# First expert layer computed transposed and gated in place in PSUM

**Profiler page.** One profiled execution on the slowest core, in us unless ns is written; L12 is line 12 of the kernel. 1 busy time (PEld: TensorE's weight loads), 2 busy tenths in 40 slices (PEclk: granted clock), 3 DMA queues, 4 the chain that ended last, 5 costly groups with the idle time before them and its releaser, 6 DMA issues.

```text
span 474.8 us, 15125 instructions
## 1 busy us (share of the span) xinstructions
PE 406.9 (86%) x4868; PEld 346.2 (73%) x4869; DVE 378.1 (80%) x1112; ACT 316.9 (67%) x792; POOL 273.3 (58%) x350
## 2 busy tenths in 40 slices
PE   0887899999999999999999999999787978889910
PEld 0555799898988989898989898898464555566600
DVE  4999979897889989898999888888777856667625
ACT  1676767686767777686768676776665667778810
POOL 4645824364838474656556483836558777666630
PEclk9999999999999999999999999999999999999965
DMA  7600479656657475756575565010322343222049
GB/s 200 244 0 3 156 244 336 215 174 192 181 173 213 146 239 155 223 180 199 167 233 182 186 180 173 22 46 24 80 70 68 124 130 89 73 74 78 30 117 315
DMA packets 43955, 70.45 MB, mean 148 GB/s; under 512 B 5066, under 2 KB 27229, under 8 KB 43796
## 3 DMA queue, kind: packets, MB, share of 16 engines
q1 hardware_dynamic: 34740, 54.00, 37.4%
q0 software_dynamic: 5776, 14.38, 9.0%
q10 hardware_dynamic: 3408, 1.70, 1.2%
HBM read 60.29 MB, written 10.82 MB: 150 GB/s over the span
## 4 chain that ended last, share of the span: by engine, by line
PE 62%; DVE 11%; issue 9%; DMA 7%; ACT 5%; POOL 4%; SPq 1%; POOLq 0%; DVEq 0%; ACTq 0%
PE bank L634 7%; PE bank L629 7%; PE bank L630 7%; PE bank L631 7%; PE o_ps L664 6%; PE o_ps L663 6%; PE o_ps L665 6%; PE bank L745 2%; POOL expert_rows L540 2%; PE bank L758 2%; DMA qk_hi<-expert_rows 2%; PE bank L747 2%; PE bank L746 2%; DMA adj_sb<-in_adj_dram 2%; DMA expert_rows<-adj_sb,y_idx 2%
## 5 line engine op out<-in xcount | busy, mean ns | idle before, releaser
L871 ACT ACTIVATE p_hi<-bank 128x512 f16<-128x512 f32 x169 | 100.9, 597 | 64.8 <-PE bank L634 62.8
L1030 DVE TENSOR_TENSOR p_lo<-bank,p_hi 128x512 f16<-128x512 f32 x169 | 116.2, 689 | 25.5 <-ACT bank L872 22.5
L663 PE MATMUL o_ps<-f_aug,p_hi 128*128 128x129 f16 x676 | 123.6, 219 | 0.5 <-DVE p_lo L1030 0.4
L664 PE MATMUL o_ps<-f_aug,p_hi 128*128 128x128 f16 x676 | 123.6, 220 | 0.0
L665 PE MATMUL o_ps<-f_aug,p_lo 128*128 128x129 f16 x676 | 123.1, 218 | 0.0
L872 ACT ACTIVATE bank<-bank 128x512 f32<-128x512 f32 x169 | 100.6, 595 | 0.0
L629 PE MATMUL bank<-qk_hi 128*128 (+1 forms) x338 | 91.9, 272 | 2.7 <-DVE mask L1023 2.7
L634 PE MATMUL bank<-id,mask 128*128 128x128 f16 x676 | 92.9, 219 | 0.0
L1023 DVE TENSOR_SCALAR mask<-adj_sb 128x512 f16<-128x512 int32 x169 | 89.8, 535 | 3.9 <-DMA adj_sb<-in_adj_dram 3.9
L631 PE MATMUL bank<-qk_hi,qk_lo 128*128 (+1 forms) x338 | 92.1, 272 | 0.0
L630 PE MATMUL bank<-qk_lo,qk_hi 128*128 (+1 forms) x338 | 92.0, 272 | 0.0
(11 more groups left out here) (191 smaller groups left out, 899.4 us busy)
## 6 DMA issues: line engine op xcount, KB each, us to landing
adj_sb<-in_adj_dram SPq DMA_DIRECT2D x24, 768.0 KB, 4.8
adj_sb<-in_adj_dram SPq DMA_DIRECT2D x12, 1024.0 KB
adj_sb<-in_adj_dram SPq DMA_DIRECT2D x12, 767.0 KB, 4.3
w_raw<-in_L_ffn_w_dram POOLq DMA_DIRECT2D x12, 512.0 KB, 4.4
adj_sb<-routed_rows SPq DMA_DIRECT2D x67, 65.0 KB
out_dram<-x_sb SPq DMA_DIRECT2D x5, 320.0 KB, 5.3
qk_hi<-expert_rows SPq DMA_DIRECT2D x4, 320.0 KB, 8.0
qk_lo<-expert_rows ACTq DMA_DIRECT2D x4, 320.0 KB, 8.7
```

The lines of the kernel that those rows point to most:

```text
L663: nc.tensor.matmul(o_ps[:, a, 0:D + 1], p_hi[:, b, at], f[:, 0:D + 1], start=first, stop=False)
L664: nc.tensor.matmul(o_ps[:, a, 0:D], p_hi[:, b, at], f[:, LO:LO + D], start=False, stop=False)
L871: nc.scalar.activation(p_hi[:, b, :], bank[b][:, :], ACT.Exp).then_inc(p_hi_done, 1)
L1030: nc.vector.tensor_tensor(p_lo[:, b, :], bank[b][:, :], p_hi[:, b, :], ALU.subtract).then_inc(p_lo_done, 1)
```

**Timings so far.**

| what | value |
|---|---|
| time, median of 3 runs | 476.37 us (474.69 to 477.21) |
| profiled execution: its time, its span | 476.52 us, 474.8 us |
| PE, DVE, ACT, POOL busy over the span | 86%, 80%, 67%, 58% |
| 360 to 380 us: PE, DVE, ACT, POOL busy | 17.44, 17.27, 12.36, 15.38 of 20 us |
| 420 to 440 us: PE, DVE, ACT, POOL busy | 17.84, 13.27, 15.29, 12.61 of 20 us |
| 460 to 475 us: PE, DVE | 0.00, 8.43 of 15 us |
| start of fp32 transposes at the head of three turns | 401.00, 413.80, 426.57 us |
| GpSimd scatter L540: 67 instructions, mean of one | 975 ns |
| granted TensorE clock, 300 to 450 us | 1.00 in every stretch |

**Reference program.**

```python
# x: (3327, 128); w1, w2: (16, 128, 256); w3: (16, 256, 128)
x = x + gnn(layernorm(x), adj, Wq, Wk)          # masked softmax attention
z = layernorm(x)
logits = z @ gate_w + gate_b                    # top 2 of 16, probabilities renormalised
h1 = einsum('bsd,edh->bseh', z, w1)
h2 = einsum('bsd,edh->bseh', z, w2)
hidden = silu(h1) * h2
expert_out = einsum('bseh,eho->bseo', hidden, w3)
x = x + einsum('bseo,bse->bso', expert_out, dispatch)
```

**Change tried.** The first layer is computed transposed: the weights are the stationary operand in four pieces of 128 columns and the transposed rows move, which gives [128 hidden x 128 rows] pieces in PSUM. The product with the Silu is written over the second half of the same PSUM bank, and the split into high and low reads it there. The fp32 transposes and their semaphore step are removed, and one slot has one of four PSUM banks throughout. For a slot, three matmuls of 512 columns with two different weight addresses become twelve of 128 columns with eight.

```diff
--- before.py
+++ after.py
@@ -175,7 +175,6 @@
         x_rows = adj_f[:, 0:8 * ROW].rearrange("p (b n) -> p b n", b=8)
         y_sb = adj_f[:, 2048:2048 + 8 * D].rearrange("p (b n) -> p b n", b=8)
         act_sb = adj_f[:, 3072:3072 + 4 * H].rearrange("p (b n) -> p b n", b=4)
-        hid_sb = adj_f[:, 4096:4096 + 4 * H].rearrange("p (b n) -> p b n", b=4)
         mask_flat = mask[:, :, :].rearrange("p a n -> p (a n)")
         xt_sb = mask_flat[:, 0:4 * CH].rearrange("p (b n) -> p b n", b=4)
         ht_hi = mask_flat[:, 1024:1024 + 4 * H].rearrange("p (b n) -> p b n", b=4)
@@ -741,22 +740,20 @@
                 if rows_first and at_least(i, 1):
                     transpose_rows(i, k8)
                 if at_least(i, 1) and before(i, SLOTS + 1):
-                    b4, b2 = (k8 - 1) % 4, (k8 - 1) % 2
-                    nc.tensor.matmul(bank[b2][:, :], xt_sb[:, b4, 0:P], w12_hi[:, bass.ds(expert, 1), :], start=True, stop=False)
-                    nc.tensor.matmul(bank[b2][:, :], xt_sb[:, b4, P:2 * P], w12_hi[:, bass.ds(expert, 1), :], start=False, stop=False)
-                    nc.tensor.matmul(bank[b2][:, :], xt_sb[:, b4, 0:P], w12_lo[:, bass.ds(expert, 1), :], start=False, stop=True).then_inc(h_ps, 1)
+                    b4 = (k8 - 1) % 4
+                    for q in range(2 * H // P):
+                        at = slice(q * P, (q + 1) * P)
+                        wh, wl = w12_hi[:, bass.ds(expert, 1), at], w12_lo[:, bass.ds(expert, 1), at]
+                        nc.tensor.matmul(bank[b4][:, at], wh, xt_sb[:, b4, 0:P], start=True, stop=False)
+                        nc.tensor.matmul(bank[b4][:, at], wh, xt_sb[:, b4, P:2 * P], start=False, stop=False)
+                        last = nc.tensor.matmul(bank[b4][:, at], wl, xt_sb[:, b4, 0:P], start=False, stop=True)
+                    last.then_inc(h_ps, 1)
                 if not rows_first and before(i, SLOTS):
                     transpose_rows(i, k8)
 
             def expert_out(i, k8, expert):
 
 
-                if at_least(i, 2) and before(i, SLOTS + 2):
-                    t, b4, b2 = i - 2, (k8 - 2) % 4, k8 % 2
-                    pe.wait_ge(hid_done, t + 1)
-                    for k in range(2):
-                        last = nc.tensor.transpose(bank[2 + b2][:, k * P:(k + 1) * P], hid_sb[:, b4, k * P:(k + 1) * P], id32[:, :])
-                    last.then_inc(ht_ps, 1)
                 if at_least(i, 3):
                     t, b4 = i - 3, (k8 - 3) % 4
                     pe.wait_ge(ht_lo_done, t + 1)
@@ -935,10 +932,10 @@
                     nc.scalar.copy(y_idx[:, k8:k8 + 1], x_rows[:, k8, D + 1:D + 2].bitcast(I32))
                     nc.scalar.copy(y_gate[:, k8:k8 + 1], x_rows[:, k8, D:D + 1]).then_inc(tail_done, 1)
                     act.wait_ge(h_ps, i + 1)
-                    nc.scalar.activation(act_sb[:, k8 % 4, :], bank[k8 % 2][:, 0:H], ACT.Silu).then_inc(act_done, 1)
+                    nc.scalar.activation(act_sb[:, k8 % 4, :], bank[k8 % 4][:, 0:H], ACT.Silu).then_inc(act_done, 1)
                 if at_least(i, 1) and before(i, SLOTS + 1):
-                    act.wait_ge(ht_ps, i)
-                    nc.scalar.copy(ht_hi[:, (k8 - 1) % 4, :], bank[2 + (k8 - 1) % 2][:, 0:H]).then_inc(ht_hi_done, 1)
+                    act.wait_ge(hid_done, i)
+                    nc.scalar.copy(ht_hi[:, (k8 - 1) % 4, :], bank[(k8 - 1) % 4][:, H:2 * H]).then_inc(ht_hi_done, 1)
                 if at_least(i, 2):
                     t, b = i - 2, (k8 - 2) % 4
                     act.wait_ge(y_ps, t + 1)
@@ -1323,11 +1320,11 @@
                 if at_least(i, 1) and before(i, SLOTS + 1):
                     b4 = (k8 - 1) % 4
                     dve.wait_ge(act_done, i)
-                    nc.vector.tensor_tensor(hid_sb[:, b4, :], act_sb[:, b4, :], bank[b4 % 2][:, H:2 * H], ALU.mult).then_inc(hid_done, 1)
+                    nc.vector.tensor_tensor(bank[b4][:, H:2 * H], act_sb[:, b4, :], bank[b4][:, H:2 * H], ALU.mult).then_inc(hid_done, 1)
                 if at_least(i, 2):
                     b4 = (k8 - 2) % 4
                     dve.wait_ge(ht_hi_done, i - 1)
-                    nc.vector.tensor_tensor(ht_lo[:, b4, :], bank[2 + b4 % 2][:, 0:H], ht_hi[:, b4, :], ALU.subtract).then_inc(ht_lo_done, 1)
+                    nc.vector.tensor_tensor(ht_lo[:, b4, :], bank[b4][:, H:2 * H], ht_hi[:, b4, :], ALU.subtract).then_inc(ht_lo_done, 1)
 
             def expert(i, k8):
                 copy_rows(i, k8)
```

**Outcome.** Run time went up by 3.6%.

The kernel after takes 493.64 us (median of 4 runs, 492.63 to 493.99) against 476.51 us before: a ratio of 1.0362 (95% interval 1.0336 to 1.0387). The profiled execution took 492.63 us with a span of 491.0 us, 16.2 us more than the span before.

The account below looks back on a forecast made before the run. The chain of row transposes, VectorE's copy and first layer bounds the loop. First layer 1 to 6 us more, heads 0.9 and end 0.6 us less: -0.5 to +4.5, put at +2.6, giving 479 us, range 473.5 to 485.

Parts of the forecast that it names:

- The copy stays, and with it the 0.75 us: Loop slot, row transposes to first layer: removing 0.23 us of fp32 transposes leaves the 0.75 us; TensorE only waits longer.
- Twelve matmuls cost 0.67 us, or 0.79 us after a stall: First layer in the loop, from 0.65 us; the second price favoured, slot 1.42 to 1.54 us, 1 to 6 us more.
- The heads of turns: At the four heads of turns the copy is long done, so the removed transposes are gained, 0.9 us in all.
- The first 27 slots: Slots where GpSimd's scatters and the routing set the pace, so no change was counted.
- the end: The last slot's shorter chain was to give about 0.6 us.
- The way to faster that was named: Loop: copy chain shortens too, slot falls to the scatter's 1.28 us, kernel 471 us; chance of over 0.5% faster 0.19.

**Why the prediction was wrong.**

The prediction was 479 us, 0.5% slower; the change made the kernel 3.6% slower, 493.6 us. The direction was right, and the size was outside the range of 473.5 to 485.

**The main cause.** The first layer's weights are picked by a register, and cutting it into four pieces raised the address changes in TensorE's instruction stream from two to eight a slot, between matmuls of 128 columns, where they show. Each change is one register instruction ahead of a matmul, in the same stream. The first layer went from 0.65 to 0.90 us and the slot from 1.40 to 1.64 us by it. With the same twelve matmuls at fixed addresses the kernel took 473.4 us instead of 493.6. With a register still, but two addresses a slot, it took 476.5 us. With the first layer of the old kernel merely cut into pieces, and nothing else of the change, it took 494.6 us. The slot of the loop was 1.34, 1.42 and 1.64 us with 4, 6 and 12 address changes in all, the w3 product's four among them: about 0.04 us for each on average. They are not alike: the first of a slot, which stands behind the wait on VectorE's copy, costs 0.08 us, and in the first layer the time shows ahead of each new piece (0.11 to 0.13 us from matmul to matmul) and not at the change inside it. That the time goes into the stream itself is also seen where the wait on the copy was taken away, by putting the row transposes ahead of the first layer of the slot before, and the kernel stayed at 493.2 us. The Trainium skill, "Perfetto Trace Analysis", section "Sequencer Loop", says that an engine's sequencer reads one instruction after another, pushes engine instructions into a queue and starts control instructions in its own microcode. The runs agree in kind; the section gives no duration for it, the 0.04 us is measured here.

**"The copy stays, and with it the 0.75 us": right.** The forecast was that the removed transposes lie in the shadow of VectorE's copy of the transposed rows, so that TensorE only waits longer. After the change the way from the row transposes to the first layer was 0.74 us against 0.75, and with the transposes left out of the old kernel no slot of the loop fell below 1.40 us. One part of these 0.75 us was not seen, though: 0.08 us of it is an address change behind the wait. With fixed addresses the way took 0.66 us, and the first layer started 0.06 us after the copy's end instead of the 0.14 us of the kernels before and after.

**"Twelve matmuls cost 0.67 us, or 0.79 us after a stall": the step that failed.** They cost 0.90 us. The forecast took eight address changes among twelve short matmuls to cost no more per matmul than in the w3 product, and the price was read from one place of the old trace, five steps behind a stall that took 0.33 instead of 0.28 us, with three address changes among them: 0.02 us each. Measured, a piece of three matmuls with two changes takes 0.23 to 0.25 us instead of 0.17, 0.03 to 0.04 us a change. The matmuls themselves were priced rightly: at fixed addresses the first layer took 0.68 us. The Trainium skill, "TensorE: Matmul & The Clock Gate", section "Wait — 56ns, not 53.3ns?", gives 55.6 ns from one matmul of 128 columns to the next at the full clock, and the trace agrees with 0.056 us; an estimate of 12 times that is 0.67 us, and knows of no address changes. Over 40 slots the mis-sized term makes 40 x 0.24 = 9.6 of the 16.2 us by which the span grew, where at most 6 us had been put.

**The heads of turns were forecast to gain 0.9 us; the four intervals compared lost about 1.7 us.** These are three heads and the passage to the last eight slots; they grew from 11.50 to 14.13 us, of which 4 x 0.24 us are the slot's own. At the heads TensorE loads the next expert numbers and jumps back. It was idle there for about 1.2 us before and 1.7 to 1.8 us after; with fixed addresses it was 1.2 to 1.4 us, and the four intervals took 10.3 us, so the loss comes with the address changes. That the stream used to run ahead of the long matmuls and no longer does would explain it; that is not shown, and neither is whether the load, the jump or something else makes the idle time. Behind two of the four heads the granted clock fell, which the forecast did not have; the slots next to them took up to 0.5 us longer.

**The first 27 slots and the end.** For the first 27 slots nothing was counted, on the ground that scatters and routing set their pace; slot 28, which lies behind them and the first head of a turn, started 2.4 us later. How much of this is the head's was not taken apart. The end was to gain 0.6 us and took 0.7 us more.

**The way to faster that was named**, a slot at the scatter's pace of 1.28 us, did not come about in any run. The fastest kernel, with fixed addresses, had 1.34 us. When there the row transposes were moved ahead as well, every second slot ran in 1.12 us, but the way through Silu, product and split then held up the other, and the kernel took 476.1 us.

**What to carry to other kernels.**

Where an operand is picked by a register, count the address changes in the engine's stream as well as the columns: here each cost about 0.04 us on average beside matmuls of 0.056 us, nothing visible between matmuls of 0.22 us, and 0.08 us where one stands behind a wait. Before cutting a long matmul into pieces, see whether the pieces can share an address. And work taken from an engine that waits for another at the end of the same stretch is no gain; look at which wait ends last, and at the one that stands right behind it.

**What the runs showed of the hardware that was not expected.**

- Weight loads were not the cost: twelve matmuls with a stationary operand each stepped by 0.056 us at fixed addresses, and with the rows stationary and the weights moving the cut first layer was as slow as with the weights stationary (0.89 and 0.90 us).
- An address that is set behind a wait delays the first matmul after it: from the end of VectorE's copy to the first layer it was 0.14 us with a register address and 0.06 us with a fixed one.
- TensorE's clock fell to its lower level within a loop that looks busy. After 1.76 us of idleness at the head of a turn, the granted clock of the next 4.1 us was 0.58 and matmuls of 128 columns stepped by 0.11 us, the level of 1.2 GHz; after 1.78 us at another head they stepped by 0.06 us, the level of 2.4 GHz.
- Taking the fp32 transposes alone out of the old kernel made it 0.6% slower (479.5 us, 1.0041 to 1.0084). The reason stays open.
